# Row maxima's blocks in another order, and the value products of two attention steps issued together

### What does this kernel compute?

```python
x = L0_attn_x                                   # (4, 1024, 256) f32
# attention: 16 heads of 16, ALiBi, causal, on layernorm(x)
scores = einsum('bhid,bhjd->bhij', q, k) / 4 + alibi
scores = where(causal, scores, -inf)
x = x + einsum('bhij,bhjd->bhid', softmax(scores), v) @ o_w
# mixture of 8 experts, each token to the one with the largest affinity
y = layernorm(x)
eid = argmax(y @ centroids.T);  alpha = sigmoid(sum(y * centroids[eid]))
xln = layernorm(y) * ln_g[eid] + ln_b[eid]
h = relu(xln @ w1[eid] + b1[eid])
x = x + y + alpha * (h @ w2[eid] + b2[eid])     # 256 -> 1024 -> 256
```

### Which lines change?

The twelve blocks of the maxima are dealt to the steps in another order; the four blocks of the first half of the rows are then done after step 6 instead of step 3, so the split of their maxima, the turn and its copy sit four, two and two steps later (end of step 7, step 8, step 9). The value products of steps s-3 and s-2 are both issued in odd step s, in place of those of step s-2 in every step. A fourth buffer of probabilities (8 KB per partition) is added; `no_tok` moves into a part of the arena that is free at its time, and `csum`, which was not used, goes.

```diff
--- before.py
+++ after.py
@@ -42,6 +42,7 @@
 TABS = E * (FC + 3 * DC)
 LOW = -3.0e38
 UNROLL = 3
+PROBS = 4
 KS, KE = 99, 102
 
 QPART = (0, 0, 0, 1, 1, 2)
@@ -57,8 +58,9 @@
 NS = len(STEPS)
 
 
-CHUNKS = [(3, 0), (1, 0), (2, 0), (0, 0),
-          (6, 1), (5, 1), (7, 0), (7, 1), (6, 0), (5, 0), (4, 0), (4, 1)]
+CHUNKS = [(2, 0), (0, 0), (4, 0), (1, 0), (6, 1), (5, 1),
+          (3, 0), (7, 1), (5, 0), (6, 0), (7, 0), (4, 1)]
+HALF_DONE = 1 + max(s for s, (t, c) in enumerate(CHUNKS) if t < TC)
 
 
 def first_col(s):
@@ -106,7 +108,7 @@
                 yield "out", n - 1, 1
             if s == 5 and three is not None:
                 yield "rank", three, 0
-            if s == 6 and not is_last:
+            if s == HALF_DONE + 1 and not is_last:
                 yield "maxima", n + 1, 0
             if s in (7, 9) and one is not None:
                 yield "at", one, s // 8
@@ -210,7 +212,6 @@
         wos = sb("wos", [P, DC, D], F32)
         tok_id = sb("tok_id", [P, T], I32)
         cst = sb("cst", [P, 96], F32)
-        no_tok = sb("no_tok", [P, LISTS // P], I32)
         tabs = sb("tabs", [P, P], F32)
         tabT = sb("tabT", [P, TABS], F32)
         b2r = sb("b2r", [P, E * D], F32)
@@ -229,7 +230,6 @@
         ranks = sb("ranks", [P, 2, TC, E], F32)
         halves = sb("halves", [P, 3, E], F32)
         places = sb("places", [P, TC, E], F32)
-        csum = sb("csum", [P, E], F32)
         ohB = sb("ohB", [P, 2, TC, E], BF16)
         slot = sb("slot", [P, 2, TC], I32)
         tcmp = sb("tcmp", [P, 40 * 8], F32)
@@ -244,7 +244,7 @@
         ids_s = [sb(f"ids_s{u}", [P, 1], I32) for u in range(UNROLL)]
         alph = sb("alph", [P, UNROLL, 3], F32)
 
-        ARENA = 44040
+        ARENA = 44040 + 2048
         arena = sb("arena", [P, ARENA], F32)
 
         def carve(at, shape, dt=F32):
@@ -295,7 +295,10 @@
         aoT, c0 = carve(c0, [DC, HALF])
         ys, c0 = carve(c0, [TC, D])
         yT, c0 = carve(c0, [DC, HALF])
+        no_tok = arena[:, c0:c0 + LISTS // P].bitcast(I32)
         pks, c0 = carve(c0, [2, TC, PK])
+        v, c0 = carve(c0, [HG, HALF])
+        probs.append(v)
 
 
         w1s, w2_at = carve(0, [E, DC * F])
@@ -659,7 +662,7 @@
                 v = nm[:, 0]
                 r = nm[:, 1]
                 if half == 0:
-                    pool.wait_ge(max_s, 48 * n + 16)
+                    pool.wait_ge(max_s, 48 * n + 4 * HALF_DONE)
                 else:
                     pool.wait_ge(comb_s, n + 1)
                 after(pool, mt_ready, k)
@@ -751,7 +754,7 @@
             def select_causal(n, s):
 
                 c = first_col(s)
-                block_cols = probs[s % 3][:, :, c:c + P]
+                block_cols = probs[s % PROBS][:, :, c:c + P]
                 pool.wait_ge(exp_s, 24 * n + 2 * s + 2)
                 pool.affine_select(out=block_cols, in_=block_cols, pattern=[[0, HG], [1, P]], compare_op=ALU.is_ge,
                                    fill=0.0, base=0, channel_multiplier=-1).then_inc(causal_s, 1)
@@ -774,8 +777,6 @@
                         group_values(n + 1, (u + 1) % UNROLL)
                     if s == 3 and three is not None:
                         count_experts(three)
-                    if s == 4 and not is_last:
-                        maxima_parts(n + 1, 0)
                     if two is not None:
                         if s == 4:
                             deviations(two)
@@ -798,6 +799,8 @@
                             put_ids(three, (0, 1))
                         if s in (8, 9):
                             put_ids(three, (s - 6,))
+                    if s == HALF_DONE and not is_last:
+                        maxima_parts(n + 1, 0)
                 if not is_last:
                     maxima_parts(n + 1, 1)
 
@@ -930,7 +933,7 @@
                         copy_mt(n, 1)
                     if s == 6 and three is not None:
                         copy_rank(three)
-                    if s == 7 and n + 1 < NG:
+                    if s == HALF_DONE + 2 and n + 1 < NG:
                         copy_mt(n + 1, 0)
                     if s in (8, 10) and one is not None:
                         copy_at(one, s // 10)
@@ -941,8 +944,8 @@
                     for p in range(2):
                         act.wait_ge(st_ready, 24 * n + 2 * s + p + 1)
                         if p == 0:
-                            after(act, pv_s, 12 * n + s - 2)
-                        act.activation(probs[s % 3][:, 2 * p:2 * p + 2, c:], ps[:, 2 * p:2 * p + 2, c:],
+                            after(act, pv_s, 12 * n + s - 3)
+                        act.activation(probs[s % PROBS][:, 2 * p:2 * p + 2, c:], ps[:, 2 * p:2 * p + 2, c:],
                                        ACT.Exp).then_inc(exp_s, 1)
                         if p == 0:
                             if s == OUT_AT[1] and n > 0:
@@ -1393,7 +1396,7 @@
                 else:
                     pe.wait_ge(exp_s, 24 * n + 2 * s + 2)
                 for h in range(HG):
-                    mm = pe.matmul(ps[32 * h:32 * h + 32, 6, c:], v_grp[u][:, kt, h, :], probs[s % 3][:, h, c:],
+                    mm = pe.matmul(ps[32 * h:32 * h + 32, 6, c:], v_grp[u][:, kt, h, :], probs[s % PROBS][:, h, c:],
                                    start=(kt == 0), stop=(s in (3, NS - 1)))
                 mm.then_inc(pv_s, 1)
 
@@ -1411,7 +1414,7 @@
             for s in range(3, NS):
                 for h in range(HG):
                     score_chunk(0, 0, s, h)
-                if s == 6:
+                if s == HALF_DONE + 1:
                     turn_maxima(0, 0)
 
             def turn_attention(j, c):
@@ -1489,7 +1492,6 @@
                     if s == 4:
                         pe.wait_ge(m_in[1], 48 * n + 48)
 
-                    behind = (n, u, s - 2) if s >= 2 else (n - 1, (u + 2) % UNROLL, NS - 2 + s)
                     exp_scores(n, u, s, 0)
                     if not is_last:
                         score_chunk(n + 1, nxt, s, 0)
@@ -1497,8 +1499,12 @@
                     exp_scores(n, u, s, 1)
                     if not is_last:
                         score_chunk(n + 1, nxt, s, 2)
-                    if s >= 2 or n > 0:
-                        values(*behind)
+                    if s == 1 and n > 0:
+                        values(n - 1, (u + 2) % UNROLL, NS - 2)
+                        values(n - 1, (u + 2) % UNROLL, NS - 1)
+                    if s % 2 == 1 and s > 1:
+                        values(n, u, s - 3)
+                        values(n, u, s - 2)
                     if not is_last:
                         score_chunk(n + 1, nxt, s, 3)
                     if s == 0:
```

### What does the profiler show before the change?

One profiled execution on the slowest core, in us unless ns is written; L12 is line 12 of the kernel. 1 busy time (PEld: TensorE's weight loads), 2 busy tenths in 40 slices (PEclk: granted clock), 3 DMA queues, 4 the chain that ended last, 5 costly groups with the idle time before them and its releaser, 6 DMA issues.

```text
span 1093.3 us, 18554 instructions
## 1 busy us (share of the span) xinstructions
PE 958.1 (88%) x5336; PEld 508.2 (46%) x5337; DVE 669.9 (61%) x2083; ACT 458.2 (42%) x845; POOL 427.1 (39%) x712
## 2 busy tenths in 40 slices
PE   5989899999999899899898999610999999999995
PEld 3555333333434443344343433510576676767663
DVE  4476888888787777777877871520344444444442
ACT  2434166666656466655665657100222222222221
POOL 4444222333265474554654747541122223222221
PEclk9989699999999999999999999755999999999998
DMA  6764644443246509436476038893011111111100
GB/s 208 153 229 142 110 61 60 61 53 56 34 60 93 84 3 117 61 54 67 60 97 79 18 46 325 274 139 61 16 52 43 49 37 51 46 38 43 39 23 0
DMA packets 80551, 88.56 MB, mean 81 GB/s; under 512 B 22443, under 2 KB 64798, under 8 KB 80290
## 3 DMA queue, kind: packets, MB, share of 16 engines
q1 hardware_dynamic: 74468, 75.10, 37.7%
q0 software_dynamic: 6016, 12.63, 4.0%
HBM read 63.80 MB, written 26.25 MB: 82 GB/s over the span
## 4 chain that ended last, share of the span: by engine, by line
PE 73%; DVE 10%; DMA 6%; issue 4%; ACT 2%; POOL 2%; SPq 1%; POOLq 0%; DVEq 0%; ACTq 0%
PE ps L1572 13%; PE ps L1590 12%; PE ps L1396 12%; PE ps L1324 11%; PE ps L1377 8%; PE ps L1272 7%; DVE ps L1039 4%; PE ps L1336 4%; DMA packed_tokens<-arena 4%; DVE mx L1042 3%; PE ps L1435 2%; PE ps L1353 2%; DMA arena<-in_L_attn_x_dram 1%; ACT turned L900 1%; PE ps L1456 1%
## 5 line engine op out<-in xcount | busy, mean ns | idle before, releaser
L945 ACT ACTIVATE arena<-ps 128x1024 f32<-128x1024 f32 (+3 forms) x384 | 298.0, 813 | 160.9 <-PE ps L1377 160.1
L1039 DVE CUSTOM_DVE_ANT_0 ps<-ps,maskF 128x512 f32<-128x512 f32 (+3 forms) x512 | 243.0, 512 | 81.2 <-PE ps L1324 71.4
L1324 PE MATMUL ps<-arena 99*128 99x512 bf16 (+3 forms) x768 | 234.8, 341 | 43.3 <-ACT turned L900 16.6
L1377 PE MATMUL ps<-arena 102*128 102x512 bf16 (+3 forms) x768 | 190.8, 330 | 2.1 <-ACT arena L945 1.2
L1324 PEld LDWEIGHTS ps<-arena 99*128 99x128 bf16 x768 | 73.7, 97 | 247.0 <-DVE mx L1039 86.2
L1042 DVE TENSOR_REDUCE mx<-ps 128x1 f32<-128x512 f32 x256 | 165.4, 686 | 30.7 <-PE ps L1324 29.4
L1396 PE MATMUL ps<-arena 128*32 128x512 f32 (+3 forms) x1536 | 164.2, 500 | 0.0
L1272 PE MATMUL ps<-identF,arena 128*128 128x128 f32 x710 | 105.4, 279 | 62.8 <-DMA arena<-packed_tokens,ids_g 40.3
L756 POOL TENSOR_SCALAR_AFFINE_SELECT arena<-arena 128x512 f32<-128x512 f32 x128 | 81.4, 636 | 201.4 <-ACT arena L945 200.9
L1590 PE MATMUL ps<-arena 128*128 x624 | 147.3, 379 | 1.0 <-ACT arena L992 1.0
L1572 PE MATMUL ps<-arena 128*128 x312 | 142.9, 601 | 1.5 <-DVE arena L1229 1.5
(11 more groups left out here) (116 smaller groups left out, 865.0 us busy)
## 6 DMA issues: line engine op xcount, KB each, us to landing
arena<-qk_parts SPq DMA_DIRECT2D x192, 128.0 KB
arena<-in_L_ffn_w_dram SPq DMA_DIRECT2D x16, 1024.0 KB, 13.6
qk_parts<-arena SPq DMA_DIRECT2D x32, 384.0 KB, 2.5
packed_tokens<-arena SPq DMA_DIRECT2D x8, 1026.0 KB, 18.0
arena<-in_L_attn_x_dram SPq DMA_DIRECT2D x16, 512.0 KB, 5.3
arena<-mrows SPq DMA_DIRECT2D x96, 4.0 KB, 1.7
b2r<-in_L_ffn_b_dram SPq DMA_DIRECT2D x1, 1024.0 KB
ids_g<-expert_lists SPq DMA_DIRECT2D x39, 0.5 KB, 2.0
```

The source lines that it names most:

```text
L945: act.activation(probs[s % 3][:, 2 * p:2 * p + 2, c:], ps[:, 2 * p:2 * p + 2, c:], ACT.Exp).then_inc(exp_s, 1)
L1039: dve.tensor_tensor_reduce(src, src, maskF[:, HALF - w:], 1.0, LOW, ALU.add, ALU.max, dst).then_inc(max_s, 1)
L1324: pe.matmul(ps[:, score_bank(n, s, h), 0:chunk_cols(s)], q_aug[u][0:KS, t // 4, h, (t % 4) * P:(t % 4 + 1) * P], k_aug[u][0:KS, h, c * HAL ...
L1377: mm = pe.matmul(ps[:, h, c:], k_aug[u][0:KE, h, kt * P:(kt + 1) * P], q_aug[u][0:KE, half, h, c:], start=True, stop=not (s in DIAG and st ...
```

### How fast was the old version?

| what | value |
|---|---|
| time, median of 3 | 1094.64 us (1094.05 to 1095.14) |
| profiled execution | 1095.09 us, its span 1093.3 us |
| TensorE busy over the span | 958.1 us (88%) |
| VectorE busy | 669.9 us (61%) |
| ScalarE busy | 458.2 us (42%) |
| GpSimd busy | 427.1 us (39%) |
| from 200 to 680 us, scores for maxima (L1324), 512 columns | 308 matmuls, mean 386 ns |
| from 200 to 680 us, plain maxima (L1042), 512 columns | 208 instructions, mean 686 ns |
| from 200 to 680 us, masked maxima (L1039), 512 columns | 102 instructions, mean 715 ns |
| from 200 to 680 us, Exp (L945) of two heads, 1024 columns | 166 instructions, mean 1024 ns |

### What was expected?

TensorE was taken to bound attention, busy 54.57 of 60 us, closely coupled to VectorE. 95 passages x 0.25 us gave 24 us, of which 60%, 15 us, was counted: 1080 us, range 1069 to 1090 us.

### Faster or slower?

Change in run time: +4.4%.

The changed kernel took 1141.0 us (median of 4 runs, 1139.71 to 1145.97), the kernel before 1094.35 us beside it (4 runs, 1093.44 to 1095.14). The ratio is 1.0435, with a 95% interval of 1.0403 to 1.0467: slower by 46.6 us, far outside the forecast range.

The account below looks back on a forecast made before the run.

Parts of the forecast that it names:

- The saving on TensorE: In attention, pairing 192 value products removes some 95 passages into and out of them at 0.25 us each: 24 us.
- Three banks cover about 2.1 us, which just carries VectorE over a burst of 1.9 us: In attention, the three banks between TensorE and VectorE suffice where blocks are wide, but not where they have 128 columns.
- The new order gives wide blocks to the even steps, which helps: In attention's steps, the maxima's new block order was claimed to help the banks cover VectorE; no size of its own.
- 60% of a gain: Share of the 24 us TensorE saving in attention expected to arrive: 15 us, with what follows attention starting earlier by as much.
- the rival: In attention, TensorE stalls in even steps, VectorE starves in odd: 0.4 us in 96 pairs, 38 us, about 1109; slower 0.08.
- The later turn of the first maxima still has three steps before it is needed: In attention's groups, the first maxima, turned later, were claimed to keep three steps of room before their use.
- The fourth buffer of probabilities: In attention, the added buffer was claimed to remove no wait of weight by itself.

### Why was the prediction wrong?

The main cause of the measured 46.6 us: value products made two steps at a time turn TensorE's even share per step into a step with none and a step with a double one, and the three PSUM banks between TensorE and VectorE can't level that, so the two engines wait for each other in turn. With the pairing alone, the blocks' order as before, the kernel took 1146.56 us against 1100.42 (ratio 1.0412). With VectorE's maxima cut to 128 columns in both kernels the same pairing gained instead: 0.9721 against 0.9811 of the kernel before, 1070.5 us against 1080.92 (0.991 by the ratios). In a group without other jobs the changed kernel needs 34.2 us against 31.3 with nearly the same busy time of both engines, and the maxima's part of the chain of waits doubles, from 6.5 to 13.5 us. Between 200 and 680 us TensorE's matmuls wait 33.2 us for VectorE's maxima, where they waited 12.2.

Point by point:

- **The saving on TensorE, 0.25 us for each of 95 passages into and out of the value products, 24 us: right in kind, never seen in the sum.** Two sets of value products back to back take 1.85 us where single ones take 1.00 each, so 0.15 us less, plus 0.10 us at the score matmul behind. The Trainium skill, page "TensorEngine Tiling (Array Packing)", section "Key Properties", says that a change of tiling mode drains TensorE. The traces agree with a cost of that kind: 0.15 us that doesn't grow with the columns. What arrives when VectorE's maxima are short is about 10 us (1080.92 to 1070.5, 0.9% by the ratios), 0.77 us in the group without jobs.
- **"Three banks cover about 2.1 us, which just carries VectorE over a burst of 1.9 us": this is the step that failed.** The burst is the two sets of value products in a row, in which TensorE makes no scores. I priced the cover, the blocks that VectorE can still work on, as three blocks of 512 columns at 0.7 us, and put the new waits at nothing in the sum; measured, they cost some 0.7 us for each pair (below). Only three blocks of the odd step stand ahead of its burst, and TensorE gets that far only as VectorE frees the banks, so VectorE has done part of them when the burst begins. The odd steps have blocks of 128, 256, 256, 512, 512 and 128 columns, four in each step. The timeline of the changed kernel (start us, us, engine, line; L1399 is the value products, L1042 the masked maxima) shows a burst behind blocks of 128 columns:

```profile
422.94 1.71 PE L1399 MATMUL ps<-arena 128*32 128x512 f32 x16
...
423.06 0.33 DVE L1042 CUSTOM_DVE_ANT_0 ps<-ps,maskF 128x128 f32<-128x128 f32 x1
...
424.85 0.30 DVE L1042 CUSTOM_DVE_ANT_0 ps<-ps,maskF 128x128 f32<-128x128 f32 x1 [1.40 <-PE ps L1327]
...
427.37 0.57 DVE L1042 CUSTOM_DVE_ANT_0 ps<-ps,maskF 128x384 f32<-128x384 f32 x1 [1.96 <-PE ps L1327]
```

  VectorE has finished its blocks half a microsecond into the burst and stands idle for 1.40 us, and for 1.96 us more behind the job that follows. In the step after that TensorE needs VectorE's banks and waits while four maxima run. In the tenth step of a group the blocks are of 512 columns, but TensorE waits for ScalarE's copy of the turned output of the first half, which holds a bank of the ring, and the burst comes right behind: there VectorE is idle for 1.60 of 3.96 us.
- **"The new order gives wide blocks to the even steps, which helps": it did not help.** The two changes together stood at 1.0435, the pairing with the old order at 1.0412, the same within their intervals, and the group without jobs took 34.18 and 34.27 us. It could hardly help in this way: the order before already had wide blocks in the even steps (512, 384, 384, 512, 512 and 512 columns) and 256, 128, 256, 512, 512 and 128 in the odd ones, and the new order has the same widths in each kind of step, only in another sequence.
- **The sum took 60% of a gain and no loss.** I saw both halves of the mechanism and named their price as the rival, 0.4 us in each pair and 38 us in all, but gave it a chance of 0.08. Measured, a pair cost about 0.5 us net (46.6 us over 96 pairs), so with the 0.25 us saved it took some 0.7 us of new waits. The two engines' needs for each half of a pair stood in the prediction: TensorE near 1.75 us against VectorE's 2.8, then 3.7 against 2.8. Averaged over the pair it balances (5.45 against 5.6 us), and it is the average that I used. Both engines were over 80% busy in the group without jobs (29.00 and 26.41 of 31.26 us), and beside so little slack the unevenness cost time at each swing.
- **"The later turn of the first maxima still has three steps before it is needed": wrong in four groups of the order alone, in one of the changed kernel.** With the new order alone (single value products) the kernel took 1118.7 us against 1100.42. TensorE waited four times for the rows of the maxima, which three small DMAs bring into the queries, 7.1 us in all, and 27.3 us of the attention stretch ran at the 1.2 GHz level of the clock, against 3.4 us before. Steps are a bad unit for a DMA's room: three steps were 10.3 us in groups with jobs, and the last completion of the rows comes about 3 us after their issue in most groups and 10.2 to 14.8 us after it in the five where GpSimd scatters token numbers. Moving the 1 MB store away from them did not help (1123.53 us against 1103.18). In the changed kernel itself the pairing had made the groups longer, the room was 12.0 us, and only one such wait, of 1.7 us, is left there: the two losses don't add.
- **The fourth buffer of probabilities shows no cost**: with it, the new order and single value products the group without jobs took 30.90 us against 31.26.

### What carries over to other kernels?

Where two engines hand over through a short ring and both are near full, saving work on one by batching it can be worth less than the evenness that it takes away, as it was here; compare the two engines' needs for each stretch between hand-overs, not for the whole period, and price the ring's cover by the narrowest items that can stand in it when the burst begins. Ask first whether the other engine has slack: the same pairing lost 4% beside a VectorE that is 84% busy in its group, and gained 1% beside one at 50%. A small DMA that is needed at a fixed point should have its room measured in microseconds against its slowest landing in the trace, not its median.

### What was not expected of the hardware?

- The last completion of the maxima's rows (three DMAs of 4 KB) came about 3 us after their issue in most groups and 7.4 to 16.7 us after it in groups with GpSimd's 4-byte scatters in flight, while the rows' own packets, in one such group, were through within 2 us of the first. It is the completion that comes late.
- In the order alone 1.74 and 1.76 us idle on TensorE were followed by stretches at the lower clock level (0.51 and 0.55 granted in two windows), so that a wait can cost more than its own length: 7.1 us of waits and 23.9 us more at the lower level stood against 18 us lost. It is no rule: 1.88 us idle before 445.7 us in the same run were not followed by such a stretch, and with the pairing alone the clock fell four times, for 3.4 us each, with no idle time over 1.4 us in the attention stretch.
- In the order alone, at 361 to 362 us, TensorE, ScalarE and VectorE all stood still for about 1 us after the matmuls that each waited for had ended; nothing in the trace explains it.
